# Pairwise embedding products for a recommendation tower: narrow blocks turned in pairs, and the dense layers in another order

**Profiler page.** How to read it: one execution, slowest core, us unless ns; L and a number is a source line. 1 busy time by engine, 2 the same in 40 slices (tenths; PEclk the granted TensorE clock), 3 DMA queues, 4 the chain that set the end, 5 groups by cost and what they waited for, 6 DMA issues and landing times.

```text
span 689.3 us, 12044 instructions
## 1 busy us (share of the span) xinstructions
PE 649.5 (94%) x5052; PEld 330.9 (48%) x5052; DVE 453.2 (66%) x407; ACT 71.3 (10%) x156; POOL 303.0 (44%) x324
## 2 busy tenths in 40 slices
PE   0499999998999999998999999999999999999997
PEld 0266676666566666766433333333333333334342
DVE  0257778785677777785777888788888888860000
ACT  1111100101111001002111100100000000001111
POOL 6777777524776667746777777500000000000000
PEclk9999999999999999999999999999999999999999
DMA  5133444332434333443322222211111111300000
GB/s 145 45 85 109 118 124 121 107 98 81 116 103 119 105 114 113 115 115 79 102 66 66 81 70 73 71 39 57 39 52 45 50 48 38 126 1 0 1 0 0
DMA packets 29094, 52.31 MB, mean 76 GB/s; under 512 B 8529, under 2 KB 8657, under 8 KB 28914
## 3 DMA queue, kind: packets, MB, share of 16 engines
q1 hardware_dynamic: 18802, 41.04, 19.0%
q0 software_dynamic: 10240, 10.51, 7.1%
HBM read 51.51 MB, written 0.00 MB: 75 GB/s over the span
## 4 chain that ended last, share of the span: by engine, by line
PE 90%; POOL 4%; issue 2%; ACT 1%; DVE 1%; DMA 1%; DVEq 0%
PE prod L272 49%; PE zsum L297 27%; PE prod L325 10%; POOL raw L236 4%; PE turned L251 4%; PE prod L279 1%; DVE y L413 1%; DMA idx<-ids 0%; ACT y L390 0%; DMA raw<-tbl,idx 0%; ACT emb L362 0%; ACT diag L353 0%; ACT y L394 0%; DVEq L405 0%
## 5 line engine op out<-in xcount | busy, mean ns | idle before, releaser
L413 DVE TENSOR_TENSOR y<-prod,emb 128x1024 f32<-128x1024 f32 (+1 forms) x392 | 441.1, 1185 | 153.0 <-PE prod L272 152.9
L272 PE MATMUL prod<-emb,kw 64*128 64x256 f32 (+1 forms) x2280 | 364.2, 463 | 0.3
L236 POOL DMA_INDIRECT raw<-tbl,idx x320 | 302.8, 946 | 139.4 <-issue 93.6
L272 PEld LDWEIGHTS prod<-emb,kw 64*128 64x128 f32 x2280 | 213.5, 189 | 133.2 <-DVE y L413 62.5
L297 PE MATMUL zsum<-y,cst 128*32 128x256 f32 (+1 forms) x2340 | 192.9, 454 | 2.7 <-DVE y L413 2.7
L297 PEld LDWEIGHTS zsum<-y,cst 128*32 128x32 f32 x2340 | 69.8, 109 | 112.2 <-issue 44.9
L353 ACT COPY diag<-turned 64x256 f32<-64x256 f32 (+1 forms) x60 | 26.3, 438 | 374.3 <-PE turned L251 374.2
L251 PE MATMUL turned<-cst,raw 128*128 128x128 f32 x160 | 31.8, 303 | 31.3 <-DMA raw<-tbl,idx 26.1
L325 PE MATMUL prod<-z,raw 128*128 128x512 f32 x112 | 48.6, 594 | 0.0
L251 PEld LDWEIGHTS turned<-cst,raw 128*128 128x128 f32 x160 | 17.0, 145 | 60.8 <-issue 43.3
L325 PEld LDWEIGHTS prod<-z,raw 128*128 128x128 f32 x112 | 21.1, 190 | 27.5 <-issue 27.5
(11 more groups left out here) (3 smaller groups left out, 0.3 us busy)
## 6 DMA issues: line engine op xcount, KB each, us to landing
kw<-kstream SPq DMA_DIRECT2D x117, 320.0 KB
raw<-tbl,idx POOLq DMA_INDIRECT x320, 2.4
raw<-w SPq DMA_DIRECT2D x1, 1792.0 KB, 8.5
w_sb<-w SPq DMA_DIRECT2D x1, 512.0 KB, 5.9
idx<-ids SPq DMA_DIRECT2D x1, 160.0 KB, 2.8
cst<-consts SPq DMA_DIRECT2D x1, 95.0 KB, 2.8
z<-dense_t SPq DMA_DIRECT2D x1, 64.0 KB, 5.1
w_sb<-w SPq DMA_DIRECT2D x1, 1.0 KB, 5.7
```

The source lines that it names most:

```text
L236: pool.indirect_dma_start(raw[:, slot, i, EMBED * f:EMBED * (f + 1)], None, tables[field], bass.IndirectOffsetOnAxis(ap=idx[:, t, field:fi ...
L272: last = pe.matmul(acc[:, f, to], w[rows, :], emb_of[rows, kept(h, n), cols], start=True, stop=True, tile_position=(EMBED * f, 0))
L413: dve.tensor_tensor(y[:, v % Y_RING, :, used].rearrange("p f (k c) -> p f k c", k=two), prod[v % PRODS][:, :, used].rearrange("p f (k c) - ...
```

**Timings so far.**

- median of the runs: 692.54 us
- the profiled execution: 691.13 us, of which the span of the instructions is 689.3 us
- mean granted TensorE clock: 0.995 of full speed
- TensorE matmul busy: 649.5 us (94%)
- VectorE busy: 453.2 us (66%)
- GpSimd busy: 303.0 us (44%)
- ScalarE busy: 71.3 us (10%)
- dense layers, from their first matmul to the end: 617.4 to 689.3 us

**Reference program.**

```python
e = jnp.stack([tbl_0[ids[:, 0]], ..., tbl_39[ids[:, 39]]], axis=1)
z = jnp.einsum('bpk,epk,bpe->bp', e[:, row], kernel, e[:, col])
h = jnp.concatenate([z, dense_ctx], axis=1)
h = jnp.maximum(h @ W_top1 + b_top1, 0.0)   # 796 -> 512
h = jnp.maximum(h @ W_top2 + b_top2, 0.0)   # 512 -> 256
y = h @ W_top3                              # 256 -> 1
```

**Modification.** Five things are changed.

1. Narrow blocks from number 10 on are turned in pairs: four transposes into the one bank `turned`, then ACT's four copies. The due visit is that of the first of the two (`TURNS`, `DUE`).
2. The seventh group of z is no longer multiplied as 128 rows. Its 16 rows in use are gathered with the 16 dense rows into 32, `z_rest`, four times over at partitions 0, 32, 64 and 96, by 16 small DMAs from SBUF to SBUF for each half (and four loads of the dense rows at the start). The four outputs of layer 1 then take their share as four matmuls of 32 rows at four row positions of the array, into four banks.
3. Layer 3 splits the 512 columns in four: matmuls with 32 weight columns (one of them not zero) and 128 columns of data, at the four column positions of the array. The result lies in four rows, and four DMAs write it.
4. The order on PE is: six matmuls of layer 1 of half 0, the last batch of sums, the rest of layer 1 of half 0, layer 1 of half 1, layer 2 of both, layer 3 of both. Eight banks take the outputs in turn.
5. A way to move products out of PSUM by ACT (`take_out`) is added, for a set of visits that is empty, so nothing is issued for it.

```diff
+TURNS = []
+for b in range(NPARTS * BLOCKS):
+    if PARTS[b // BLOCKS][1] < HALF and b % 2 and b >= 10:
+        TURNS[-1].append(b)
+    else:
+        TURNS.append([b])
+DUE = [turn_due(blocks[0]) for blocks in TURNS]
...
-            sp.dma_start(z[DENSE_ROW:P, :, GROUPS - 1, :], dense_t).then_inc(small_in, 16)
+            for m in range(4):
+                sp.dma_start(z_rest[REST * m + 16:REST * (m + 1), :, :], dense_t).then_inc(small_in, 16)
...
-            sp.dma_start(w1_sb, w1).then_inc(w1_in, 16)
+            sp.dma_start(w1_all, w1).then_inc(w1_in, 16)
+            for h in range(HALVES):
+
+                sp.wait_ge(z_saved, (2, 3)[h] * GROUPS)
+                for m in range(4):
+                    for c in range(4):
+                        sp.dma_start(z_rest[REST * m + 4 * c:REST * m + 4 * c + 4, h, :],
+                                     z[32 * c:32 * c + 4, h, FULL, :]).then_inc(rest_in[h], 16)
             sp.wait_ge(h_ready, HALVES * (HID1 // P + HID2 // P + 1))
-            sp.dma_start(out, out_sb).then_inc(out_done, 16)
-            sp.wait_ge(out_done, 16)
+            for c in range(4):
+                sp.dma_start(out.rearrange("o (h c n) -> c o h n", h=HALVES, c=4)[c], out_sb[32 * c:32 * c + 1, :, :]
+                             ).then_inc(out_done, 16)
+            sp.wait_ge(out_done, 16 * 4)
...
+            def turn(blocks):
+                if blocks[0]:
+                    pe.wait_ge(emb_ready, blocks[0])
+                at = 0
+                for b in blocks:
+                    slot = b % RAW_RING
+                    pe.wait_ge(gathered[slot], gathers_into(b))
+                    for t in range(len(place(b // BLOCKS)[2])):
+                        last = pe.transpose(turned[:, at:at + P], raw[:, slot, t, :], ident)
+                        at += P
+                last.then_inc(block_turned, len(blocks))
...
-            while sums < NBATCH:
+            while sums < NBATCH - 1:
                 sum_batch(sums)
                 sums += 1
...
+            def first_layer_rest(h, opened):
+
+                pe.wait_ge(rest_in[h], 16 * 16)
+                for m in range(4):
+                    rows = slice(REST * m, REST * (m + 1))
+                    last = pe.matmul(banks[4 * h + m], w1_rest[rows, :], z_rest[rows, h, :], start=(m not in opened),
+                                     stop=(m in opened), tile_position=(REST * m, 0))
+                    if m in opened:
+                        last.then_inc(h_acc, 1)
...
+            def third_layer(h):
+                acc = HALVES * 6 + h
+                for k in range(HID2 // P):
+                    for c in range(4):
+                        last = pe.matmul(banks[acc % len(banks)][32 * c:32 * c + 32, 0:P], w3_sb[:, k, :],
+                                         h2[h][:, k, P * c:P * (c + 1)], start=(k == 0), stop=(k == HID2 // P - 1),
+                                         tile_position=(0, 32 * c))
+                last.then_inc(h_acc, 1)
...
+            first_layer(0, 0, start=True, stop=False)
+            sum_batch(sums)
+            first_layer_rest(0, opened=[0])
+            for m in range(1, 4):
+                first_layer(0, m, start=False, stop=True).then_inc(h_acc, 1)
+            pe.wait_ge(z_saved, 3 * GROUPS)
+            first_layer_rest(1, opened=[])
+            for m in range(4):
+                first_layer(1, m, start=False, stop=True).then_inc(h_acc, 1)
+            pe.wait_ge(h_ready, 4)
+            second_layer(0)
+            pe.wait_ge(h_ready, 8)
+            second_layer(1)
+            pe.wait_ge(h_ready, 10)
+            third_layer(0)
+            pe.wait_ge(h_ready, 12)
+            third_layer(1)
```

More of the change, by code:

```diff
@@ L98, with moved_out @@
 SUMS_DUE = [batch[-1] + LAG for batch in BATCHES]
+def moved_out(v):
+    return v >= 0 and v - max((d for d in SUMS_DUE if d <= v), default=v) in ()
+MOVED_OUT = [moved_out(v) for v in range(NVISITS)]
+COUNT = [sum(MOVED_OUT[i] == MOVED_OUT[v] for i in range(v + 1)) for v in range(NVISITS)]
+OUT_VISIT = [v for v in range(NVISITS) if MOVED_OUT[v]]
 def turn_due(b):
@@ L166, in build @@
         turned = ctx.enter_context(nc.psum_tensor("turned", [P, HALF], F32))
+        banks = [turned[:, :]] + [prod[i][:, f, :] for i in range(PRODS) for f in range(2)] + [zsum[:, :]]
         idx_in = sem("idx_in")
@@ L171, in build @@
         w1_in = sem("w1_in")
+        rest_in = [sem(f"rest_in{h}") for h in range(HALVES)]
         gathered = [sem(f"gathered{i}") for i in range(RAW_RING)]
@@ L306, in _ @@
                     sums += 1
-                while turns < NPARTS * BLOCKS and TURN[turns] <= v:
-                    turn(turns)
+                while turns < len(TURNS) and DUE[turns] <= v:
+                    turn(TURNS[turns])
                     turns += 1
                 product(v)
-            while sums < NBATCH:
+            while sums < NBATCH - 1:
                 sum_batch(sums)
                 sums += 1
-            pe.wait_ge(small_in, 16 * 5)
-            pe.wait_ge(w1_in, 16)
@@ L317, in _ @@
[L317 to L339, removed]
+            def first_layer(h, m, **flags):
+                for g in range(FULL):
+                    last = pe.matmul(banks[4 * h + m], w1_sb[:, g, P * m:P * (m + 1)], z[:, h, g, :],
+                                     start=(g == 0 and flags["start"]), stop=(g == FULL - 1 and flags["stop"]))
+                return last
@@ new lines, in first_layer_rest, with second_layer @@
+            def first_layer_rest(h, opened):
[6 more added lines that the diff above has]
+                        last.then_inc(h_acc, 1)
+            def second_layer(h):
+                for m in range(HID2 // P):
+                    acc = HALVES * 4 + 2 * h + m
+                    pe.wait_ge(h_ready, acc - len(banks) + 1)
+                    for k in range(HID1 // P):
+                        last = pe.matmul(banks[acc % len(banks)], w2_sb[:, k, P * m:P * (m + 1)], h1[h][:, k, :],
+                                         start=(k == 0), stop=(k == HID1 // P - 1))
+                    last.then_inc(h_acc, 1)
@@ L353, in save_block @@
                 act.copy(diag[EMBED * (q % 2):EMBED * (q % 2) + EMBED, d % DIAG_RING, q // 2, 0:width],
-                         turned[rows, 0:width]).then_inc(diag_saved, 1)
+                         turned[rows, at:at + width]).then_inc(diag_saved, 1)
                 if h and h * BLOCKS + n >= KEPT:
@@ L361, in save_block @@
                                              and PARTS[p][0] < HALF) + 1)
-                act.copy(emb_of[:, kept(h, n), cols], turned[:, 0:width]).then_inc(emb_ready, 1)
+                act.copy(emb_of[:, kept(h, n), cols], turned[:, at:at + width]).then_inc(emb_ready, 1)
             def save_z(i):
@@ L367, in save_z, with take_out @@
                 act.wait_ge(batch_summed, last_batch(i) + 1)
[L368 to L369 removed]
+                act.copy(z[:, h, g, cols], zsum[:, 0:PARTS[part][1]]).then_inc(z_saved, 1)
+            def take_out(v):
+                part, steps = VISITS[v]
+                used = slice(0, PARTS[part][1] * len(steps))
+                act.wait_ge(prod_ready, v + 1)
+                k = COUNT[v] - 1
+                if k >= OUT_RING:
+                    act.wait_ge(y_ready, OUT_VISIT[k - OUT_RING] + 1)
+                act.copy(taken[:, k % OUT_RING, :, used], prod[v % PRODS][:, :, used]).then_inc(out_taken, 1)
             turns, groups = 0, 0
@@ L375, in _ @@
                     groups += 1
-                while turns < NPARTS * BLOCKS and TURN[turns] <= v:
-                    save_block(turns)
+                while turns < len(TURNS) and DUE[turns] <= v:
+                    for i, b in enumerate(TURNS[turns]):
+                        save_block(b, i * PARTS[b // BLOCKS][1])
                     turns += 1
+                if MOVED_OUT[v]:
+                    take_out(v)
             while groups < NPARTS * GROUPS:
@@ L402, in _ @@
                 kind, n, m = STEPS[steps[0]]
-                dve.wait_ge(prod_ready, v + 1)
+                if MOVED_OUT[v]:
+                    dve.wait_ge(out_taken, COUNT[v])
+                    products = taken[:, (COUNT[v] - 1) % OUT_RING, :, :]
+                else:
+                    dve.wait_ge(prod_ready, v + 1)
+                    products = prod[v % PRODS]
                 if v >= Y_RING:
```

81 lines of the change are left out of this document (52 added, 29 removed).

**Outcome.** Run time went down by 2.7%.

The changed kernel takes 673.58 us (median of four runs, 673.49 to 673.63) against 692.54 us before. The ratio is 0.9728 with a 95% interval of 0.9711 to 0.9745. The time lies inside the predicted range, 0.9 us above the predicted 672.7 us.

A forecast was written before the change was run, and what follows sets the result against it. TensorE was taken as the bound (busy 94% of the span, 90% of the chain of waits). Savings of 7.94 + 1.31 + 10.55 = 19.80 us bring 692.54 to 672.7 us; forecast 670.5 to 674.5, range 669.5 to 678.

The forecast's parts named there:

- The turns: Turning narrow blocks 10 to 39 as 15 pairs: 7.94 us saved, plus 1.31 us from the granted clock.
- The price of a pair: Four transposes turning two narrow blocks together, costed at 0.59 us; 15 pairs cost 8.85 us.
- the three chains: Consecutive turns at blocks 19-21, 25-26 and 39-41, waiting for ScalarE's copies: 3.08, 1.72 and 4.29 us before.
- the price of the clock's fall: Granted clock at 0.53 behind the turns of blocks 39 to 41; 1.31 us claimed as saved.
- the third chain: Turns of blocks 39, 40 and 41 in a row, 312.27 to 316.56, 4.29 us before.
- The dense part: From the last products (614.15) to the span's end: 64.60 us, so 10.55 us earlier.
- the output: Four output DMAs after the last copy: 0.02 + 1.61, then three more issues at 1.11, at most 2.3 us.
- 32-row matmuls, each half: Four matmuls on 32 rows in layer 1, eight records: 0.93 side by side plus 0.15 for tile changes, 1.08 us.
- wait, layer 3, up to the copy: Wait for the last relu 0.98 with half 0's layer 3 inside, half 1's layer 3 0.93, then 0.19 to ScalarE's copy.
- the slower outcome: Rival: small transfers each wait for the one before to land, 22.4 us late, 695.1 us; 4 in 100.
- The 32-row matmuls do overlap: Against the rival that they overlap in twos or not at all: 1.8 to 5.1 us more, 674.5 to 677.8; 12 in 100.
- VectorE did not become the bound: Against the rival that VectorE bounds the narrow parts and the 7.94 us turns into waiting: 680.6 us; 5 in 100.

The follow-up runs named there:

- The experiment with one position: Changed kernel with the four 32-row matmuls of each half all at row position 0, reading the same 32 rows; 681.62 us.

**Why the prediction was right, and where it missed.**

**The turns: right.** 9.25 us were predicted, 8.97 measured between the marks. The price of a pair (0.59) and the three chains came as read from the rows, and the split, 2.3 for pairing and the rest for neighbours, was measured apart. What lacks is in the price of the clock's fall. The prediction took 3.19 us for the 28 records behind the third chain at full clock, scaled from 32 in another place. In the changed kernel these 28 take from 309.95 to 313.48, 3.53 us, so the fall had cost 4.50 - 3.53 = 0.97 and not 1.31. The Trainium skill says that idle stretches between bursts of matmuls drop the clock to half (TensorE: Matmul & The Clock Gate, HAM oscillation — how this bites in real kernels). The trace agrees with it here: with the waits the fall went. The experiment with one position adds a fall that no idle time came before, and there the measurement decides.

**The dense part: right in the sum but for the output.** 64.60 us were predicted from the last products to the end, 65.19 measured. Step by step:

| step | predicted | measured |
|---|---|---|
| six matmuls, then the sums | 5.19 + 1.91 | 5.35 + 1.84 |
| 32-row matmuls, each half | 1.08 | 1.07 |
| layer 1, 36 and 48 records | 15.58, 20.77 | 15.65, 20.80 |
| layer 2, 32 records | 13.85 | 13.74 |
| wait, layer 3, up to the copy | 0.98 + 0.93 + 0.19 | 0.77 + 0.69 + 0.02 |
| copy | 0.30 | 0.27 |
| output, to the end | 2.74 | 3.92 |

**The step that failed** is the output: "I take 3 x 0.37 = 1.11, at most 2.3". It was 3.92 - 1.63 = 2.29, the other end of that bound. The row it was read from, 0.32 us for the output DMA of one row of 4 KB, is not what a DMA of two pieces from one row costs; such an issue takes 0.61 us, as a single one does in the version with one DMA. That version splits the 2.29: 0.5 us are a DMA from four rows instead of one (2.1 against 1.63), and 1.8 are the three issues more. Why an issue takes 0.32 us in one case and 0.61 in the other, no run here shows. The wait, layer 3 and the step to the copy were 0.62 us quicker than predicted (1.48 against 2.10) and make up for half of it. That the dense part missed by only 0.59 us is luck to that extent.

**The start was taken as alike in both kernels.** The prediction subtracted its gain from the median of before, so it assumed that the medians of both kernels have the same start. It had no run to show that. It came out so: 692.54 less 673.58 is 18.96 us, and 19.80 less the 0.28 and the 0.59 us above is 18.93; five later runs gave 692.40 less 673.43. The two profiled executions differ by 17.6 us only. That of before was one of the shorter ones of its kernel (its runs reach from 690.9 to 693.9 us) and that of the changed kernel one of the longer (671.9 to 673.8). Where the clock falls and how long the gathers of block 6 or 7 take to land vary with nothing changed.

**The rivals.** The small transfers were issued 0.62 us apart, and the matmuls that read them started without a wait 16.1 us after the first issue. One transfer behind the other's landing, at 2.4 us each, would have taken 38.4, so the slower outcome did not come; 6.2 us lay between the last issue and the use. The 32-row matmuls do overlap. The Trainium skill gives 3.07 as the measured gain of four such matmuls (TensorE: Matmul & The Clock Gate, Measured speedup vs the span model), by which the estimate was 1.13 us. Measured are 3.4 times and 1.07 us, so the trace agrees in kind and is somewhat better. VectorE did not become the bound. TensorE's waits for it, all ahead of sums, come to 1.3 us where they were 2.7:

```profile
PE zsum L343 <- DVE y L510: 1.3, 4, 0.4
```

**What to carry to other kernels.**

Where an engine that is the bound hands work to another and waits for it back, look in the order for two such steps in a row: here moving the turns apart at three places gained 6.67 us, and all the pairing of turns 2.30. Work that does not depend on the last result (here six matmuls of layer 1, or the other half) belongs into the wait for it. At the very end count DMA issues: three more, for the same bytes, gave back 1.8 of the 11.8 us that the dense layers would have gained.

**What the runs showed of the hardware.**

- Four float32 matmuls of 32 rows, 128 columns of weights and 512 of data took 3.63 us in one row position, 1.92 in two and 1.07 in four.
- The granted clock fell to 0.50 behind the 3.63 and the 3.75 us of matmuls in one 32-row position, twice in one execution, though TensorE was busy for all of 3.70 us in the first of these stretches. In two and four positions it stayed at 1.00.
- Behind the waits of the third chain of turns (TensorE busy 0.98 of 3.3 us) the granted clock fell in three executions of three; where the turns stood apart it was 1.00 there in eleven of eleven.
- A turn of four transposes takes 0.59 us whether they read one slot of the ring or two.
- A DMA issue on SyncE took 0.32 us for one row of 4 KB and 0.61 us for the output in pieces; four of these in a row end 1.8 us later than one.
- Executions of the changed kernel differ by 1.8 us (671.93 to 673.75). Two profiles of the kernel before differ by 0.96 us at block 8, all of it from the first 46 us.
